# A two-layer transformer and state-space kernel: LN sums, y updates and first columns moved between engines, with new order tables

**Profile.** One profiled execution on the slowest core, in us unless ns is written; L12 is line 12 of the kernel. 1 busy time (PEld: TensorE's weight loads), 2 busy tenths in 40 slices (PEclk: granted clock), 3 DMA queues, 4 the chain that ended last, 5 costly groups with the idle time before them and its releaser, 6 DMA issues. The chain is left out here.

```text
span 803.2 us, 12946 instructions
## 1 busy us (share of the span) xinstructions
PE 744.3 (93%) x3956; PEld 647.8 (81%) x3956; DVE 589.6 (73%) x775; ACT 516.0 (64%) x1224; POOL 532.9 (66%) x424
## 2 busy tenths in 40 slices
...
GB/s 197 160 143 160 120 156 132 158 134 248 158 92 145 126 71 145 177 74 119 67 159 147 141 119 28 236 171 16 118 26 74 139 124 34 27 80 28 1 2 27
DMA packets 35901, 89.92 MB, mean 112 GB/s; under 512 B 4529, under 2 KB 9961, under 8 KB 35833
## 3 DMA queue, kind: packets, MB, share of 16 engines
...
## 5 line engine op out<-in xcount | busy, mean ns | idle before, releaser
L1323 POOL TENSOR_TENSOR bu<-du,Bb 128x1024 f32<-128x1024 f32 x128 | 302.1, 2365 | 33.4 <-DVE hs L1006 31.4
L1006 DVE TENSOR_TENSOR_SCAN hs<-dA,bu 128x512 f32<-128x512 f32 x256 | 300.6, 1208 | 21.3 <-ACT dA L1217 16.2
L1217 ACT ACTIVATE dA<-dt,negA 128x255 f32<-128x255 f32 x512 | 218.6, 463 | 71.8 <-DVE hs L1006 69.1
L607 PE MATMUL fr<-xn,ring 128*128 128x256 f32 x992 | 223.9, 382 | 0.4
L607 PEld LDWEIGHTS fr<-xn,ring 128*128 128x128 f32 x992 | 187.9, 192 | 26.8 <-DVE h L943 1.3
L1022 DVE SCALAR_TENSOR_TENSOR yacc<-fr,ct,yacc 128x512 f32<-128x512 f32 x210 | 147.8, 739 | 33.9 <-PE fr L610 32.9
L610 PE MATMUL fr<-cst,hs 128*128 128x128 f32 x1024 | 143.4, 284 | 25.5 <-DVE hs L1006 14.2
L610 PEld LDWEIGHTS fr<-cst,hs 128*128 128x128 f32 x1024 | 123.1, 147 | 43.2 <-issue 18.5
L1259 POOL TENSOR_TENSOR h<-h,sig 128x256 f32<-128x256 f32 x40 | 28.9, 730 | 143.7 <-ACT sig L1061 143.6
L607 PE MATMUL acc<-h,down_sb 128*128 128x256 f32 x320 | 75.2, 380 | 1.3 <-DMA down_sb<-down_w 0.9
L607 PEld LDWEIGHTS acc<-h,down_sb 128*128 128x128 f32 x320 | 59.2, 190 | 8.9 <-issue 1.1
...
## 6 DMA issues: line engine op xcount, KB each, us to landing
...
```

The lines of the kernel that those rows point to most:

```text
L607: return nc.tensor.matmul(out, w, x, start=start, stop=stop, skip_group_check=True)
L1006: V.tensor_tensor_scan(hs[:, K % NHS, cols], dA[p % 2][:, :], bu[:, K % NBU, cols], 0.0, ALU.mult, ALU.add).then_inc(s_scan, 1)
L1217: m = A(dA[p % 2][:, d * tb + 1:(d + 1) * tb], dt[:, j, 1:tb], ACT.Exp, scale=negA[:, j, n:n + 1])
L1323: TT(b, du[:, jg * JG:(jg + 1) * JG, 0:tb], Bb[:, n:n + 1, 0:tb].to_broadcast([P, JG, tb]), ALU.mult).then_inc(s_bu, 1)
```

**Timings so far.**

| What | Value |
|---|---|
| median of 3 runs | 807.5 us (805.43 to 807.68) |
| the profiled execution | 804.98 us, span 803.2 us |
| PE busy | 744.3 us (93%) |
| DVE busy | 589.6 us (73%) |
| ACT busy | 516.0 us (64%) |
| POOL busy | 532.9 us (66%) |
| first and last scan piece | from 198 to 783 us |
| mean granted TensorE clock | 0.976 of full speed |

**Computes.**

```python
dA = jnp.exp(dt_t[..., None] * A)
state = state * dA + (dt_t * u_t)[..., None] * B_t[:, None, :]
y = jnp.einsum('bdn,bn->bd', state, C_t)
...
y = ys.transpose(1, 0, 2) + x * D
y = y * jax.nn.silu(gate)
return y @ W_out.T
...
ab = jnp.matmul(lora_a, lora_b)
output2 = jnp.matmul(x, ab) * (ALPHA / R)
```

**Modification.**

1. `TENSOR_Y` is empty: in block 3 VectorE adds the 30 odd pieces with n > 0 into `yacc`; `ya`, `yo` and their `cy` are gone.
2. `TENSOR_SUMS` is 1: the four LayerNorm sums of blocks 1 and 2 are made by four matmuls each instead of a VectorE reduction and one matmul; block 0 adds its quarters by two VectorE additions in place of one reduction.
3. For blocks 1 to 3 GpSimd makes columns 1 to 255 of B*du. The first columns of all 16 states are made together (`c0`), and ScalarE copies them in (`hd`, 128x4 each).
4. Constants that VectorE prepared are prepared by GpSimd; the dt weights are loaded later, `lb1` earlier and by SP; three of the four low-rank products (`ab`) stand between mean and variance of the first LayerNorm.
5. All order tables are new. The last feed-forward steps of block 3 (`gu:8`, `gu:9`, `down:5` to `down:9`) run in the table of block 2's scan, not block 1's, and `tay:1` to `tay:3` of block 1 come after the first `dx`.

```diff
-TENSOR_Y = (3,)
-TENSOR_SUMS = 3
+TENSOR_Y = ()
+TENSOR_SUMS = 1
...
 TENSOR_ORDER = (
-    ab:0+/0 mean0+/0 var0+ ab:1+/1 ab:2+/2 ab:3+/0 ab:4+/1 router+/2 updelta+/0 lora+/1 experts+ base+ mean0++/0
+    ab:0+/0 mean0+/1 ab:1+/0 ab:2+/2 ab:3+/3 var0+ ab:4+/0 base+ router+/0 updelta+/1 lora+/0 experts+ mean0++/2
...
-    tp:62-/0 tp:63-/1 g:1/2 yt:2-/0 yt:3-/1 tp:0/3 tp:1/2 down:9+ dx:2/0 dx:3/1 tp:2/3 tp:3/3 ffn1- tp:4/0
+    yt:2-/0 yt:3-/1 gu:8+/3 gu:9+/0 tp:0/1 tp:1/2 down:5+ tp:2/1 down:6+ tp:3/1 tp:4/2 tp:5/3 down:7+ tp:6/1
...
-            def add_up(src, sm, tb, sem_):
-                V.tensor_reduce(sm[:, 0:tb], src[:, :, 0:tb].rearrange("p k t -> p t k"), AX_X,
-                                ALU.add).then_inc(sem_, 2)
+            def add_up(src, sm, tb, sem_, n):
+                V.tensor_tensor(sq[:, 0:2, 0:tb], src[:, 0:2, 0:tb], src[:, 2:4, 0:tb], ALU.add).then_inc(sem_, 1)
+                dve.wait_ge(sem_, n + 1)
+                V.tensor_tensor(sm[:, 0:tb], sq[:, 0, 0:tb], sq[:, 1, 0:tb], ALU.add).then_inc(sem_, 1)
...
+                elif s == "hd":
+
+                    jg, n, K = unit(i, c)
+                    act.wait_ge(s_c0, 2 * c - 2 + jg + 1)
+                    after(act, s_scan, pieces_to(K - NBU))
+                    b = bu[:, K % NBU, 0:JG * tb].rearrange("p (j t) -> p j t", j=JG)
+                    A(b[:, :, 0:1], c0[:, jg * JG:(jg + 1) * JG, n:n + 1], ACT.Copy).then_inc(s_hd, 1)
...
                     pool.wait_ge(s_save, NU * (c - 1) + NS * (i + 1))
-                    TT(c0[:, jj, :], c0[:, jj, :], hprev[:, jj, :], ALU.mult).then_inc(s_c0, 1)
+                    TT(c0[:, jj, :], c0[:, jj, :], hprev[:, jj, :], ALU.mult).then_inc(s_cc, 1)
+                    pool.wait_ge(s_du, NP * c + 2 * i + 2)
+                    for k in range(4):
+                        pool.wait_ge(s_bb[k], 16 * c + 16)
+                    TT(bu0[:, :, :], du[:, jj, 0:1].to_broadcast([P, JG, NS]),
+                       Bb[:, :, 0:1].rearrange("p n o -> p o n").to_broadcast([P, JG, NS]), ALU.mult).then_inc(s_cc, 1)
+                    pool.wait_ge(s_cc, 2 * (2 * c - 2 + i) + 2)
+                    TT(c0[:, jj, :], c0[:, jj, :], bu0[:, :, :], ALU.add).then_inc(s_c0, 1)
...
-                    b = bu[:, K % NBU, 0:JG * tb].rearrange("p (j t) -> p j t", j=JG)
-                    TT(b, du[:, jg * JG:(jg + 1) * JG, 0:tb], Bb[:, n:n + 1, 0:tb].to_broadcast([P, JG, tb]),
+                    b = bu[:, K % NBU, 0:JG * tb].rearrange("p (j t) -> p j t", j=JG)[:, :, lo:tb]
+                    TT(b, du[:, jg * JG:(jg + 1) * JG, lo:tb], Bb[:, n:n + 1, lo:tb].to_broadcast([P, JG, tb - lo]),
                        ALU.mult).then_inc(s_bu, 1)
-                    if c:
-                        pool.wait_ge(s_c0, 2 * c - 2 + jg + 1)
-                        pool.wait_ge(s_bu, K + 1)
-                        TT(b[:, :, 0:1], b[:, :, 0:1], c0[:, jg * JG:(jg + 1) * JG, n:n + 1],
-                           ALU.add).then_inc(s_hd, 1)
```

More of the change, by code:

```diff
@@ L81 @@
[L81 to L90, removed]
@@ L91 @@
-    """,
-    """
[L93 to L102, removed]
@@ new lines @@
+    gu:0+/3 loraout+ gu:1+/0 down:0+ tay:0+ down:1+ tay:1+ tay:2+ gu:2+/0 gu:3+/1 down:2+ gu:4+/0 down:3+
+    gu:5+/0 down:4+ gu:6+/0 down:5+ gu:7+/0 down:6+ gu:8+/0 gu:9+/1 down:7+ down:8+ var0++ down:9+ tay:3+
+    router++/0 updelta++/1 mean1+/0 lora++/2 experts++
+    """,
+    """
+    mean0++/3 base+ var1 gu:0+/1 winx:0/0 winx:1/1 winx:2/0 winx:3/1 gu:1+/2 gu:2+/0 gu:3+/2 gu:4+/0 tay:0+ wx/1
+    down:0+ rms down:1+ gu:5+/2 ct/0 dx:0/1 dx:1/0 down:2+ down:3+ tay:1+ tay:2+ down:4+ down:5+ tay:3+ gu:6+/0
@@ new lines @@
+    gu:7+/1 tp:0/0 tp:1/2 loraout+ gu:8+/0 down:6+ gu:9+/0 down:7+ down:8+ var0++ down:9+ g:0/0 router++/1
+    updelta++/0 lora++/1 experts++ base++ g:1/0 dx:2/1 tp:2/2 dx:3/0 tp:3/3 tp:4/2 tay:0++ tp:5/2 tp:6/3
+    mean1+/1 tp:7/2 tp:8/3 tay:1++ tp:9/2 var1+ tp:10/2 tp:11/3 tay:2++ winx:0+/0 winx:1+/1 winx:2+/0 tp:12/2
+    tp:13/3 winx:3+/1 tp:14/2 tp:15/3 tay:3++ tp:16/2 tp:17/3 loraout++ tp:18/2 tp:19/3 tp:20/2 tp:21/3 tp:22/2
+    tp:23/3 gu:0++/0 tp:24/2 tp:25/3 tp:26/0 gu:1++/2 tp:27/0 tp:28/3 tp:29/2 g:2/0 tp:30/2 tp:31/1 gu:2++/0
@@ new lines @@
+    g:3/1 yt:0/0 yt:1/2 tp:32/3 tp:33/1 tp:34/0 down:0++ tp:35/1 gu:3++/0 gu:4++/1 gu:5++/0 tp:36/2 tp:37/3
+    down:1++ tp:38/2 tp:39/3 down:2++ tp:40/1 tp:41/2 gu:6++/3 wx+/0 tp:42/1 tp:43/2 down:3++ rms+ tp:44/1
+    tp:45/2 gu:7++/3 ct+/0 tp:46/1 tp:47/2 dx:0+/0 down:4++ tp:48/1 down:5++ dx:1+/1 tp:49/2 tp:50/3 tp:51/2
+    down:6++ tp:52/3 tp:53/2 gu:8++/0 tp:54/2 tp:55/3 down:7++ tp:56/2 tp:57/3 tp:58/0 tp:59/2 gu:9++/3
+    """,
+    """
+    mean0++/0 tp:60-/1 tp:61-/2 g:0/3 var0++ tp:62-/1 tp:63-/2 down:8+ g:1/3 dx:2/0 yt:2-/1 yt:3-/2 dx:3/3
@@ new lines @@
+    down:9+ tp:0/1 tp:1/2 tp:2/1 ffn1- tp:3/1 tp:4/2 mean1+/0 tp:5/1 tp:6/2 wout:0- tp:7/1 tp:8/2 var1+ tp:9/1
+    tp:10/2 wout:1- winx:0+/0 winx:1+/1 router++/0 tp:11/2 tp:12/3 tp:13/0 wout:2- tp:14/1 wout:3- tp:15/2
+    tp:16/0 tp:17/3 updelta++/1 winx:2+/0 tp:18/2 tp:19/3 base++ tp:20/0 tp:21/1 g:2/2 tp:22/0 tp:23/1 lora++/3
+    experts++ tay:0++ tp:24/0 tp:25/1 tp:26/2 tp:27/3 loraout++ winx:3+/0 tp:28/1 tp:29/2 g:3/3 tp:30/0 tp:31/1
+    gu:0++/2 yt:0/0 yt:1/1 tp:32/3 tp:33/2 tay:1++ tp:34/0 tp:35/1 gu:1++/2 tp:36/0 tp:37/1 tp:38/3 tp:39/2
@@ new lines @@
+    tay:2++ wx+/0 tp:40/1 tp:41/2 tp:42/3 tay:3++ rms+ tp:43/1 gu:2++/2 ct+/0 tp:44/1 tp:45/3 dx:0+/0 down:0++
+    tp:46/1 tp:47/3 down:1++ tp:48/1 tp:49/3 dx:1+/2 gu:3++/0 tp:50/1 tp:51/3 tp:52/0 gu:4++/1 tp:53/0 tp:54/3
+    down:2++ tp:55/0 gu:5++/2 tp:56/0 tp:57/1 gu:6++/3 tp:58/0 tp:59/1 gu:7++/2 tp:60/0 tp:61/1 down:3++ tp:62/0
+    tp:63/1 down:4++
+    """,
+    """
+    yt:2-/0 yt:3-/1 gu:8+/3 gu:9+/0 tp:0/1 tp:1/2 down:5+ tp:2/1 down:6+ tp:3/1 tp:4/2 tp:5/3 down:7+ tp:6/1
+    tp:7/2 g:0/3 down:8+ tp:8/0 tp:9/1 tp:10/2 tp:11/3 g:1/0 dx:2/1 tp:12/2 tp:13/3 dx:3/0 down:9+ tp:14/2
@@ new lines @@
+    tp:15/3 ffn1- mean1+/1 tp:16/2 tp:17/3 wout:0- var1+ tp:18/2 tp:19/3 wout:1- winx:0+/0 winx:1+/1 winx:2+/0
+    tp:20/2 tp:21/3 winx:3+/1 tp:22/2 tp:23/3 wout:2- tp:24/2 tp:25/3 wout:3- tp:26/2 tp:27/3 tp:28/2 tp:29/3
+    tp:30/2 tp:31/3 yt:0/2 yt:1/3 tp:32/2 tp:33/0 tp:34/3 tp:35/2 tp:36/0 tp:37/3 g:2/2 tp:38/0 tp:39/1 g:3/0
+    tp:40/1 tp:41/2 tp:42/3 tp:43/0 g:0+/0 tp:44/1 tp:45/2 tp:46/3 tp:47/0 wx+/1 tp:48/0 tp:49/2 g:1+/3 rms+
+    tp:50/0 tp:51/2 tp:52/3 tp:53/0 ct+/1 dx:0+/2 dx:1+/1 tp:54/0 tp:55/3 dx:2+/0 tp:56/2 tp:57/3 tp:58/2
@@ new lines @@
+    tp:59/3 tp:60/2 tp:61/3 dx:3+/1 tp:62/2 tp:63/3 yt:2/2 yt:3/3
+    """,
+    """
+    tp:0/2 tp:1/3 tp:2/2 tp:3/3 tp:4/2 tp:5/3 tp:6/2 tp:7/3 ffn1- tp:8/2 tp:9/3 wout:0- tp:10/2 tp:11/3 wout:1-
+    tp:12/0 tp:13/2 tp:14/3 wout:2- tp:15/0 tp:16/2 tp:17/3 wout:3- tp:18/0 tp:19/1 tp:20/2 tp:21/3 tp:22/0
+    tp:23/1 g:2/2 ffn1 tp:24/0 tp:25/1 tp:26/2 tp:27/3 tp:28/0 tp:29/1 g:3/2 tp:30/0 tp:31/1 yt:0/0 yt:1/1
+    tp:32/2 tp:33/3 tp:34/0 tp:35/1 wout:0 wout:1 tp:36/0 tp:37/1 tp:38/2 tp:39/3 tp:40/0 tp:41/1 tp:42/2
@@ L122 @@
+    tp:43/3 tp:44/0 tp:45/1 tp:46/2 tp:47/0 tp:48/0 tp:49/1 tp:50/2 tp:51/0 tp:52/0 tp:53/1 tp:54/2 tp:55/0
+    tp:56/0 tp:57/1 tp:58/2 tp:59/0 tp:60/0 tp:61/1 tp:62/2 tp:63/0 yt:2/1 yt:3/0 wout:2 wout:3
     """,
@@ L145 @@
[L145 to L149, removed]
@@ L150 @@
-    dt_c:0+ st:51 sc:54 st:52 st:53 sc:55 sc:56 gu:7++ st:54 st:55 dt_c:1+ sc:57 sc:58 st:56 st:57 gu:8++ sc:59
-    sc:60 st:58 st:59 gu:9++ sc:61 sc:62 g:0+ sc:63 st:60 st:61
-    """,
-    """
-    sc:0 st:62- st:63- sc:1 sc:2 g:1 fin:2- fin:3- sc:3 sc:4 x1+ st:2 sc:5 sc:6 sc:7 dt_c:2 sc:8 sc:9 st:3 sc:10
-    st:4 sc:11 mean1+ st:5 st:6 sc:12 sc:13 st:7 st:8 var1+ dt_c:3 sc:14 sc:15 st:9 st:10 sc:16 sc:17 st:11
-    st:12 st:13 sc:18 sc:19 sc:20 st:14 st:15 st:16 st:17 sc:21 sc:22 st:18 st:19 out- sc:23 sc:24 sc:25 sc:26
@@ L169 @@
-    st:52 sc:56 st:54 sc:57 sc:58 st:56 sc:59 sc:60 st:58 sc:61 sc:62 st:60 sc:63 st:62 fin:2 fin:3 out
+    xsum0+ mean0+ sqsum0+ ab:1+ ab:2+ var0+ ab:3+ ab:4+ router+ power+ experts+ gu:0+ gu:1+ gu:2+ gu:3+ gu:4+
+    gu:5+ gu:6+ gu:7+ gu:8+ mean0++ gu:9+ var0++ x1+ xsum1+ router++ mean1+ power++ experts++ sqsum1+ var1+
+    gu:0++ conv:0+ conv:1+ conv:2+ gu:1++ gu:2++ conv:3+ gu:3++ rms+ gu:4++ gu:5++ dt_c:0+ dt_c:1+
+    """,
+    """
+    sc:0 sc:1 sc:2 gu:6+ sc:3 sc:4 gu:7+ sc:5 sc:6 sc:7 sc:8 gu:8+ sc:9 mean0++ gu:9+ var0++ x1+ g:0 router++
@@ new lines @@
+    power++ experts++ g:1 st:2 st:3 st:4 sc:10 sc:11 dt_c:2 st:5 st:6 sc:12 mean1+ st:7 st:8 sc:13 sc:14 st:9
+    sc:15 st:10 var1+ st:11 dt_c:3 sc:16 sc:17 sc:18 sc:19 st:12 st:13 sc:20 sc:21 st:14 st:15 sc:22 sc:23 st:16
+    st:17 st:18 st:19 sc:24 st:20 st:21 sc:25 st:22 st:23 sc:26 sc:27 gu:0++ st:24 st:25 st:26 sc:28 sc:29
+    gu:1++ st:27 st:28 st:29 sc:30 sc:31 g:2 st:30 st:31 sc:32 sc:33 gu:2++ sc:34 sc:35 g:3 fin:0 fin:1 sc:36
```

(74 more changed lines are left out.)

183 lines of the change are left out of this document (58 added, 125 removed).

**Outcome.** Change in run time: +0.75%.

The changed kernel takes 811.53 us (median of 10 runs, 809.35 to 814.22) against 806.12 us (802.56 to 808.12) for the kernel before in the same session: 1.0075 times as long, 95% interval 1.0053 to 1.0098. It is slower by 5.4 us. Its profiled execution has a span of 807.7 us, against 803.2 us before.

A forecast was written before the change was run, and what follows sets the result against it. TensorE was taken to set the pace until about 580 us, then GpSimd and VectorE. The terms -9 - 4 + 8 + 1 gave -4 us, with the new orders about -8, so 799 us, range 784 to 812 for 8 times in 10.

The forecast's parts named there:

- The start: First 20 us: low-rank products fill the wait for the variance and shorter additions replace two reductions; 6 us off.
- The scans of blocks 0 and 1: Blocks 0 and 1: sums add 10 us, moved steps remove about 17; with the start, block 2's scan begins 9 us earlier.
- Block 2: Block 2: moved feed-forward steps fill TensorE's gaps and GpSimd loses a third of its first-column additions; 4 us off.
- Block 3: Block 3: VectorE gets 30 more additions, 22 us, of which 14 fill its idle time; 8 us more.
- The tail: After block 3's scan: the tail is now three additions long; 1 us more.
- The few us that the new orders were to recover in the middle: Middle of the kernel: new orders recover a few us more of the waits, taking the sum from -4 to about -8.
- The way to the other side: VectorE takes all 22 us into the end, block 2's earlier start is lost to waits: 814 us; slower had chance 0.22.

**Why the prediction failed.**

The prediction said 799 us and faster, in a range from 784 to 812 us; the time is 811.5 us and slower. The main cause of the slower kernel is the step that gave VectorE 30 more additions of 740 ns in the last block, where it already set the pace. With these additions put back on ScalarE and TensorE, and the last table back in its old order with them, the kernel took 800.5 us, 0.9939 (0.9919 to 0.9958) of the kernel before: all the rest of the change gains 6 us, and this part costs 11. With the additions kept in place and order but shrunk to 8 columns it took 806.1 us, so their pure VectorE time costs at least 5.4 us, with 6.4 us of them still running.

The prediction had put 9 us on this part, in block 3 and the tail, so its largest error lies elsewhere: in block 2, which was to take 4 us less and took 6.0 us more. Step by step:

- The start, said to bring 6 us, agrees with the trace: TensorE does 12.48 instead of 7.17 us of work in the first 20 us, 5.3 us more. The first scan piece comes 12.4 us sooner. `tay:1` to `tay:3` of block 1, which stood ahead of its inputs on TensorE, come later now; that this is the reason is read from the tables and not tested.
- The scans of blocks 0 and 1, said to end 9 us earlier with 13 as the most, ended 14.8 us earlier (the first piece of block 2 at 519.4 instead of 534.2 us). Over all traces with these tables it is 10 to 15 us. The mechanism held, and the sum was right or a little small. One of the five `down` steps in it (`down:9`) had run in the table of block 2's scan before as well, so some 15 us of TensorE's work moved and not 17.
- Block 2, said to take 4 us less because moved feed-forward steps would fill TensorE's gaps, took 6.0 us more. This is the step that failed by the most, and with the wrong sign. The steps did not meet the gaps: they ran at the front of the block, where TensorE worked 15.00 of 15 us, while the gaps lie after 595 us. TensorE was still idle for 19.6 us there, against 22.9 us in the last 82.6 us of that block before. The time was lost behind the moved steps. At piece 24 the block was 7.1 us ahead of the kernel before, and in the next four pieces it lost 10.1 us, 8.66 us of it in one wait of VectorE for a piece that stood behind three other steps (`winx`, 48 matmuls, 10.52 us) which the new order puts in a row. VectorE's own work in the block also grew, from 126.5 to 130.8 us, 2.5 us of it for feed-forward steps; the prediction counted only TensorE's part. The cause is read from the trace: no run moved the steps back or took the three apart, so how much each of the two costs stays open.
- Block 3, said to cost 8 us of the additions' 22, cost 10.8. The mechanism was right, and both terms were off. The 14 us of VectorE idle time that were to be filled were not there: VectorE was idle for 6.7 us of the first 58.5 us and for 1.1 us of the next 48.5 us, 7.8 us in all and not some 20, and only 3.3 us of them were filled. That the miss is no larger is luck: VectorE's busy time in the stretch rose by 14.1 us and not by 22, as three of the 30 additions fall behind the last piece, the last steps of block 2 were done earlier than before, and neighbouring instructions overlap a little.
- The tail, said to cost 1 us because three additions stand in it, cost 2.6. From the last scan piece to the output product it grew by 0.9 us (four additions follow that piece instead of one), as forecast. The term that was missing is TensorE's granted clock. Without the additions into y TensorE works 9.86 of 20 us at the end, the clock falls from 1.00 to 0.59, and the output product takes 8.86 instead of 7.17 us. With 20 transposes without any use run just ahead of it, it took 7.17 us again.
- The few us that the new orders were to recover in the middle did not come; the wait behind the three `winx` steps is one that the new order made. That term was hope and not a row.

The way to the other side that the prediction named was that VectorE takes all 22 us into the end and the earlier start of block 2 is lost to its waits, for 814 us. Both happened, at about half their size or less: 10.8 us in block 3, and 6.0 of the 14.8 us in block 2.

On the fall of the clock, the Trainium skill, TensorE: Matmul & The Clock Gate, Part 1: The HAM clock gate, says that "the default state is throttled, and activity releases the throttle", with 1.2 and 2.4 GHz as the two levels. This case's trace agrees: near the end eight transposes take 1.94 us behind a wait of 2.98 us in the changed kernel, at a granted clock of 0.50, and 1.06 us in the kernel before, at 1.00, where TensorE's waits there are under 1 us.

What stays open is the rest of the 11 us, behind the 5.4 us of VectorE's additions and the 1.7 us of the output product. Some 2.4 us of it lie between pieces 32 and 63 of block 3, where the low clock and the order of the last table are both possible. Extra transposes raised the clock to 0.94 and more, but delayed the pieces and made the kernel slower, at 817 and 833 us.
